# Two attention sweeps: the products with the values move from the second slot of a period to its fourth, behind the next scores; the output bias becomes a product over 128 rows

### What does this kernel compute?

```python
# attention, layer 0 and layer 1; in layer 1 q, k, v and the output have a bias
scores = einsum('bhqd,bhkd->bhqk', Q, K) / sqrt(16)
scores = where(mask == 0, -1e9, scores)          # layer 0 only
probs  = softmax(scores, axis=-1)
x = x + einsum('bhqk,bhkd->bhqd', probs, V) @ w_o (+ b_o in layer 1)
# experts: layer 0 picks 8 of 64 with capacity 128, layer 1 picks 6 of 32 and one of 16 anchors
x = x + routed(layernorm(x)) + shared(layernorm(x)) (+ 0.1 * anchor in layer 1)
```

### What does the change do?

In a period below the last, `values(u - 2)` is issued behind `scores(u + 1)` in slot 3 and not in slot 1. The logarithm and exponential that invert the sums (`rest`) move from slot 2 to slot 5 of odd periods, `divide` from slot 4 of an odd period to slot 0 of the following even one, and `finish` starts in slot 1 of that even period, three slots later than before. The last two tiles keep their places. In layer 1, the bias of the output projection was a product of one row of ones with one row of bias; now it has 128 rows, of which the bias fills the first and zeros the others, cleared once by GpSimd.

```diff
-        BO = sb("BO", [1, D])
+        BO = sb("BO", [P, D])
@@ sweep
-                    if slot == 4 and u % 2 and 0 <= u - 2:
-                        active.append(finish((u - 2) // 2, active))
+                    if slot == 1 and u % 2 == 0 and 4 <= u < NU:
+                        active.append(finish((u - 4) // 2, active))
+                    elif u == NU - 1 and slot == 4:
+                        active.append(finish(NT - 2, active))
                     elif u == NU and slot == 5:
                         active.append(finish(NT - 1, active))
@@ TensorE, finish
-                        pairs.append((ones[0:1, :], BO[0:1, :]))
+                        pairs.append((ones, BO[:, :]))
@@ TensorE, main
-                    elif slot == 1 and 0 <= u - 2 < NU:
+                    elif slot == 1 and u == NU - 1:
                         values(u - 2)
...
                         if ahead and (l or u >= 0):
                             scores(u + 1)
+                        if 0 <= u - 2 < NU - 3:
+                            values(u - 2)
@@ SyncE
+            w.wait_ge("p_set", 1)
...
-                    (BV, a["bv"].partition_broadcast(P)), (BO[:, :], a["bo"].unsqueeze(0)), (BQK[:, :], a["bqk"]),
+                    (BV, a["bv"].partition_broadcast(P)), (BO[0:1, :], a["bo"].unsqueeze(0)), (BQK[:, :], a["bqk"]),
@@ GpSimd
+            e.memset(BO[:, :], 0.0).then_inc(S["p_va"], 1)
@@ ScalarE, main
-                    if slot == 2 and u % 2 and 0 <= u - 2 < NU:
+                    if slot == (2 if u == NU - 1 else 5) and u % 2 and 0 <= u - 2 < NU:
                         rest((u - 3) // 2)
@@ VectorE, main
                         cap(u, 0) if l == 0 else highest(u, 0)
+                        if u % 2 == 0 and u >= 4:
+                            divide((u - 4) // 2)
...
-                        if 0 <= u - 2 < NU and u % 2:
-                            divide((u - 3) // 2)
+                        if u == NU - 1:
+                            divide(NT - 2)
```

### What does the profiler show before the change?

One profiled execution on the slowest core, in us unless ns is written; L12 is line 12 of the kernel. 1 busy time (PEld: TensorE's weight loads), 2 busy tenths in 40 slices (PEclk: granted clock), 3 DMA queues, 4 the chain that ended last, 5 costly groups with the idle time before them and its releaser, 6 DMA issues. The chain is left out here.

```text
span 1000.5 us, 23162 instructions
## 1 busy us (share of the span) xinstructions
PE 875.8 (88%) x6360; PEld 656.5 (66%) x6360; DVE 655.2 (65%) x3235; ACT 484.4 (48%) x1594; POOL 537.3 (54%) x543
## 2 busy tenths in 40 slices
PE   5888888768999999787999998888999999999960
PEld 3566666554688888354776676655887877777730
DVE  2678888653354555345699999676665666666587
ACT  2777777652133334113776665420455555555520
POOL 1006666777044445699425666756555656656630
PEclk9899999887999999895999998568999999999955
DMA  9999521107599972755302222587688555554497
GB/s 323 351 375 343 199 78 61 29 19 271 182 310 314 318 235 95 271 207 210 127 31 88 94 88 99 215 348 245 205 248 256 169 153 148 153 154 138 130 413 245
DMA packets 114064, 198.53 MB, mean 198 GB/s; under 512 B 18712, under 2 KB 86381, under 8 KB 110866
## 3 DMA queue, kind: packets, MB, share of 16 engines
q1 hardware_dynamic: 83922, 138.27, 42.3%
q0 software_dynamic: 22944, 50.38, 13.7%
q10 hardware_dynamic: 7072, 8.40, 2.6%
HBM read 113.72 MB, written 98.72 MB: 212 GB/s over the span
## 5 line engine op out<-in xcount | busy, mean ns | idle before, releaser
L990 POOL DMA_INDIRECT buf<-R,RI x240 | 235.6, 982 | 214.4 <-ACT R L1142 104.8
L775 PE MATMUL PS<-R,XT 128*128 x632 | 154.8, 369 | 5.8 <-DVE XT L1612 5.8
L1026 POOL DMA_INDIRECT yb<-YT,DI x98 | 95.3, 973 | 93.6 <-DVE DI L1605 84.6
L1612 DVE COPY XT<-PS 128x256 f32<-128x256 f32 x222 | 94.1, 424 | 47.3 <-PE PS L320 44.0
L315 PE MATMUL PS<-R 128*128 128x256 f32 (+2 forms) x352 | 112.6, 455 | 14.0 <-DMA R<-in_ctxT 10.2
L775 PEld LDWEIGHTS PS<-R,XT 128*128 128x128 f32 x632 | 106.5, 198 | 14.1 <-issue 6.8
L791 PE MATMUL PS<-R,AT 128*128 (+1 forms) x316 | 101.0, 403 | 0.0
L1317 ACT ACTIVATE SL<-PS 128x128 f32<-128x128 f32 (+1 forms) x158 | 42.2, 267 | 112.9 <-PE PS L775 112.9
L1142 ACT ACTIVATE R<-R,MX 128x120 f32<-128x120 f32 x256 | 80.1, 387 | 32.8 <-DVE MX L1438 32.7
L315 PEld LDWEIGHTS PS<-R 128*128 128x128 f32 (+1 forms) x352 | 66.8, 207 | 44.0 <-issue 33.1
L1142 ACT ACTIVATE R<-PS,MX 128x120 f32<-128x120 f32 x256 | 71.6, 368 | 31.1 <-DVE MX L1438 30.0
(11 more groups left out here) (208 smaller groups left out, 1883.2 us busy)
## 6 DMA issues: line engine op xcount, KB each, us to landing
R<-in_ew SPq DMA_DIRECT2D x64, 384.0 KB, 5.4
BX<-buf SPq DMA_DIRECT2D x128, 140.0 KB
yb<-Z SPq DMA_DIRECT2D x16, 1024.0 KB
R<-yb SPq DMA_DIRECT2D x16, 1024.0 KB, 4.8
R<-buf SPq DMA_DIRECT2D x94, 140.0 KB
R<-in_w SPq DMA_DIRECT2D x8, 1536.0 KB, 10.9
R<-yb SPq DMA_DIRECT2D x8, 1536.0 KB, 10.2
buf<-Z SPq DMA_DIRECT2D x8, 1120.0 KB, 13.6
```

The source lines that it names most:

```text
L775: x = e.matmul(PS[:, 2 + j % 2, 0:2 * wd], XT[:, j % 3, k, :], src[:, bass.ds(regs[j], 1), k * 2 * wd:(k + 1) * 2 * wd].rearrange("p a n - ...
L990: e.indirect_dma_start(out=(buf1 if l else buf0)[:, :], out_offset=bass.IndirectOffsetOnAxis(ap=RI[:, n % 6, k:k + 1].bitcast(U32), axis=0 ...
L1026: e.indirect_dma_start(out=yb[:, :], out_offset=bass.IndirectOffsetOnAxis(ap=DI[:, j:j + 1].bitcast(U32), axis=0), in_=(YTS0 if i < E0 els ...
L1612: e.tensor_copy(XT[:, j % 3, :, :], two(PS[:, j % 2, 0:256])).then_inc(S["d_xt"], 1)
```

### What were the times without the change?

| | |
|---|---|
| time, median of 3 runs | 1001.03 us (1001.02 to 1001.82) |
| the profiled execution's own time | 1002.25 us |
| its span | 1000.5 us |
| granted TensorE clock, mean | 0.916 |
| TensorE matmuls busy | 875.8 us (88%) |
| VectorE busy | 655.2 us (65%) |
| GpSimd busy | 537.3 us (54%) |
| ScalarE busy | 484.4 us (48%) |

### Did it help?

Run time went up by 4.3%.

The kernel became slower: 1043.89 us (1041.8 to 1048.41), against 1001.03 us; the ratio is 1.0432, with a 95% interval of 1.0415 to 1.0448. The span of the profiled execution grew from 1000.5 to 1040.2 us, and nearly all of that lies in the two sweeps.

What follows compares the result with a forecast made beforehand. The prediction took VectorE to bound both layers' sweeps. From 1001.0 us it took 3 us for layer 0 and 1.5 us for layer 1, giving 996.5 us, with a range of 989 to 1003 us.

Steps and rivals of the forecast that it cites:

- TensorE's wait ahead of the products with the values goes: Layer 0's sweep: TensorE's wait for ScalarE's copy of the transposed exponentials, 14.3 us in 100 us, largely goes.
- VectorE bounds layer 0's sweep, and that half of its waits for the inverted sums and the router logits goes, 9 us in all: Layer 0's sweep: half of VectorE's waits of 5.7 and 5.5 us per 100 goes, some 9 us over 170 us.
- the later start of `finish` takes back 2.7 us: Layer 0's end: `finish` starts three slots, half a period of 5.4 us, later, taking 2.7 us back from about 6 us.
- GpSimd's scatters cap what layer 0 can gain: Layer 0's sweep end: scatters run without pause, 20 in 25 us against 17 mid-sweep; only about 6 us of gain counts.
- layer 1 can change only by up to 6 us, since VectorE is 96% busy, and gains 1.5 us: Layer 1's sweep: VectorE busy 24.06 of 25 us, so at most 4% of 150 us can be had; gain put at 1.5 us.
- the wider bias product is nearly free: Layer 1's bias product over 128 rows: TensorE's idle, 16 x 0.33 = 5.3 us, mostly goes, nearly all off VectorE's path.
- The rival, 1006 us: Both layers: `divide` waits for `rest`, `finish` meets worse places, 2.7 us lost each, no pace gained; slower, chance 0.18.

### Why was the prediction wrong?

The prediction was 996.5 us; measured were 1043.89 us, outside its range and on the other side. The main cause of the loss is the start of `finish` three slots later: moved alone, it made the kernel 36.9 us slower (1036.51 us against 999.65 us), while a start twelve slots later, a whole cycle of two periods, cost only 10.8 us (1013.65 us against 1002.9 us). Its small operations fell to places behind the large ones on the in-order engines, and the sweep's pace itself dropped. Between 60 and 200 us VectorE waited 0.8 us for the exponential of the shared gate in the kernel before, 11.1 us with `finish` three slots later, and again 0.8 us with `finish` twelve slots later. A sweep is measured here from its first to its last scores product, in the profiled execution.

- **That TensorE's wait ahead of the products with the values goes: right, and worth nothing.** It was 13.6 us in layer 0 between 60 and 200 us, and is absent after. (The 14.3 us in 100 us that the prediction gave are the wait of the weight loads; the products' own was 11.2 us.) In its place TensorE waited 21.2 us there for VectorE's masking, ahead of the next scores.
- **That VectorE bounds layer 0's sweep, and that half of its waits for the inverted sums and the router logits goes, 9 us in all: the first step that failed.** The two waits, 11.2 us in 100, did not fill the rest, as it said: at 20.6 of 25 us busy, VectorE was idle about 17.6 us in 100. It sets the pace only as one member of a ring, in which TensorE's scores wait for VectorE's masking, the exponentials on ScalarE for the maxima, and VectorE for small results that stand behind those exponentials. Its waits grew: between 85 and 210 us it was busy 96.68 us before and 87.03 us after, and between 60 and 200 us it waited 16.0 us for the shared gate's exponential, which stood behind ScalarE's second four exponentials of the period. With that exponential moved one slot forward this wait fell to 0.4 us, the division's wait for the inverted sums rose from 3.1 to 19.0 us, and the time was 1045.06 us, as slow as before that move. With layer 0's division also taken out from between the two maskings, the time was 1036.16 us and layer 0's sweep 199.5 us, against 206.5 us in the changed kernel. Looking at each wait as time to be had took no account of the next one behind it.
- **That the later start of `finish` takes back 2.7 us: the step that failed most.** It was priced as a delay, half a period once. Its price was pace: 17.9 us in layer 0's sweep and 12.3 us in layer 1's, when moved alone.
- **That GpSimd's scatters cap what layer 0 can gain.** There was no gain to cap, so the runs don't test it. In the changed kernel GpSimd too had 14 scatters in 110 to 135 us instead of 17.
- **That layer 1 can change only by up to 6 us, since VectorE is 96% busy, and gains 1.5 us: wrong in sign.** A high busy share bounds the gain, not the loss. Layer 1's sweep grew by 13.7 us. With `finish` put back at its old place and all else as changed it took 174.8 us, 1.4 us less than before: there the moved products, inversion and division cost nothing. Which wait closes layer 1's ring is open. ScalarE's wait ahead of the inversion, 12.1 us between 530 and 630 us, isn't it: with only `finish` moved that wait is absent, and the sweep still took 188.5 us against 176.2.
- **That the wider bias product is nearly free: right.** Alone it measured 0.9989 of the time before (0.9973 to 1.0004). The idle time ahead of it, 6.6 us over the 16 tiles, did go, and no gain came of it that the runs resolve.
- **The rival, 1006 us, named the right place and the wrong price.** It had `finish` meeting ScalarE and VectorE at worse places, and took the old pace as the floor. Its other part, the division waiting for the inversion, was hidden in the changed kernel: that wait was 3.1 us between 60 and 200 us, against 9.1 us before, and came out at 19.0 us once the gate's exponential was out of its way.

The parts don't add. With `finish` at its old place, the rest of the change cost layer 0 35.1 us, more than the whole change did (22.9 us), since the output projection then came ahead of the moved division and waited 24.0 us for it. With the products with the values put back in slot 1, the time was 1054.71 us, since they waited 24.3 us for the late division. So the late division goes better with the new order on TensorE and the later `finish` than without either of them, but layer 0 kept its old pace in none of the kernels that had the late division, nor in the one that had only `finish` three slots later.

TensorE's clock took a part in layer 0. Between 85 and 210 us the granted clock was 0.97 before and 0.89 after. In the changed kernel it fell within the microsecond after 116 us to 1.2 of 2.4 GHz, right behind a wait of 2.38 us for the masking that ended at 116 us, and it was there from 117 to 123 us although TensorE was busy throughout. By the Trainium skill, the page "TensorE: Matmul & The Clock Gate", section "Part 1: The HAM clock gate", this clock depends on how busy the engine has been. The trace agrees in that the fall came behind an idle time; the mean busy share over 25 us doesn't tell the two levels apart, as the clock was 0.86 with 19.88 us busy in layer 0 and 1.00 with 20.27 us in layer 1. The clock isn't the main cause. Layer 1's sweep lost its 13.7 us at a granted clock of 1.00 between 525 and 625 us, against 0.97 before. And in layer 0 the kernels with `finish` three and twelve slots later had nearly the same clock between 60 and 205 us, 0.94 and 0.95, and sweeps of 201.5 and 186.0 us. How much of the changed kernel's 22.9 us the clock adds to the waits isn't separated.

### What carries over to other kernels?

Where several in-order engines work a software pipeline with small operations woven in, price a shift of the woven chain by listing, on each engine, which large operation each small one now stands behind, and which engine waits for it; a shift by a whole cycle is the control. A wait in the profile is only the first in its queue: before counting it as a gain, look up what the next operations on that engine wait for, and when those come. The Trainium skill's page "Trainium Architecture — The Big Picture", section "Inside one NeuronCore", says that the engines run their own instruction streams and meet only in semaphores. The trace agrees: VectorE waited up to 1.7 us a tile for an operation of 0.19 us, because that operation stood behind 1.25 us of exponentials in ScalarE's stream. Moving that operation alone gained nothing, since the next one VectorE needed stood behind the same exponentials.

### What did the runs show of the hardware that was not expected?

Four products over 256 columns of the same form took 1.13 us before, at a granted clock of 1.00, and 1.83 us in the changed kernel, where they began within the stretch from 117 to 123 us in which the granted clock was 0.50. The two lines are of the kernel before, and after (both from the timeline):

```profile
120.69 1.13 PE L315 MATMUL PS<-R 128*128 128x256 f32 x4
```

```profile
121.65 1.83 PE L315 MATMUL PS<-R 128*128 128x256 f32 x4
```

The fall of the clock came right behind TensorE's wait of 2.38 us for the masking; behind one of 1.83 us, at 131.32 us, the clock stayed at 1.00. So a ring of waits in which TensorE idles can lengthen the very products that others in the ring wait for.
